# A token tower, state-space layer and quantized feed-forward: summing the states with accumulating transposes, on longer rings

### What is the reference?

```python
h = h0
x = layernorm(h)                                   # (B, 512, 192)
bc = x @ W_bc; B_sel, C_sel = bc[..., :16], bc[..., 16:]
delta = softplus(x @ W_dt @ W_dtp + b_dt)
delta = delta * rsqrt(mean(delta * delta) + 1e-6) * rms_scale
delta = soft_clamp(delta, 0.0001, 10.0)
half = 0.5 * delta[..., None] * A
A_bar = (1 + half) / (1 - half)
B_bar = sqrt(delta)[..., None] * B_sel[:, :, None, :] / (1 - half)
Bx = B_bar * (0.5 * (x + x_prev))[..., None]
all_h = scan(h_t = A_bar_t * h_(t-1) + Bx_t)       # 192 x 16 states per token
y = sum(C_sel[:, :, None, :] * all_h, -1)
h = h + y + D_param * x                            # "h1"
h = h + ffn(layernorm(h))
```

### What was edited?

Summing: each scanned and weighted tile e is now transposed block by block into PSUM, with accumulation over the groups, so that tokens are on partitions and no fold matrix, copy or final turn is needed. A reduction on VectorE adds the three banks' pairs of states to h1. The skip terms and the start terms (s times kappa, made on ScalarE) are added by products with the identity. GpSimd's part of w is four `tensor_scalar` products, one per block of 128 tokens, with one number per token (partition), in place of one spread product. The abar ring grows from 8 to 12 and the e ring from 9 to 12; w is built three groups ahead and not two; the skip terms, the second sequence's setup, the feed-forward steps and the quantization are placed later. The two down products of the first sequence move behind the loop. Softplus takes max(x, min(ln(1 + exp x), 60)) and has one ScalarE step less per sequence.

```diff
-    VR, WR, AR, ER, CR = 3, 4, 8, 9, 4
-    CHUNK = 256
+    VR, WR, AR, ER, CR = 3, 4, 12, 12, 4
+    AHEAD, SUM_LAG = (12, 9), 8
...
-        W_ALL_BY_POOL = (1, 2)
+        W_ALL_BY_POOL = (1, 2, 3)
+        W_AHEAD = 3
...
         def write_w_state(eng, group, a):
             b, g = divmod(group, GROUPS)
-            return eng.tensor_tensor(w[:, group % WR, :, :, a], s[b][:, :, :].rearrange("p j (q d) -> p j q d", q=TG),
-                                     bc[b][:, :, 2 * g + a:2 * g + a + 1].unsqueeze(3).broadcast_to([P, JB, TG, DH]), ALU.mult)
+            for j in range(JB):
+                last = eng.tensor_scalar(w[:, group % WR, j, :, a], s[b][:, j, :].rearrange("p (q d) -> p q d", q=TG),
+                                         bc[b][:, j, 2 * g + a:2 * g + a + 1], None, ALU.mult)
+            return last
...
-                if group == 1:
-                    skip_terms(0)
+                if group == 4:
+                    scaled_input(1)
                 if group == 5:
-                    scaled_input(1)
-                if group == GROUPS:
-                    skip_terms(1)
-                if group == GROUPS + 2:
+                    skip_product(0)
+                if group == 6:
+                    skip_sum(0)
+                if group == GROUPS + 4:
                     rstd_of_h1()
...
             def softplus(b):
-                    last = nc.scalar.activation(part, pre[b][:, a, 0:2 * D], ACT.Abs)
+                    last = nc.scalar.activation(part, pre[b][:, a, 0:2 * D], ACT.Exp)
                 last.then_inc(soft_log, 1)
-                act.wait_ge(soft_log, 3 * b + 1)
-                nc.scalar.activation(soft[b][:, :, :], soft[b][:, :, :], ACT.Exp, scale=-1.0).then_inc(soft_log, 1)
...
             def make_h1(b, half):
-                dve.wait_ge(rest_done, b + 1)
-                dve.wait_ge(y_turned, 2 * b + half + 1)
-                nc.vector.tensor_tensor(acc[b][:, part, :], e_ps[:, 2 + half, 0:2 * D].rearrange("p (j d) -> p j d", j=2),
-                                        skip[b][:, part, :], ALU.add).then_inc(h1_done, 1)
+                dve.wait_ge(summed, TILES * (b + 1))
+                nc.vector.reduce_sum(acc[b][:, part, :].rearrange("p j (q d) -> p q j d", q=TG), y_half(half),
+                                     axis=AXX).then_inc(h1_done, 1)
...
-                if k == SCALED_AT:
-                    scale_first(0)
-
-            weigh_states(BATCH * GROUPS - 1)
+
             make_h1(LAST, 0)
             make_h1(LAST, 1)
...
+            scale_first(0)
             dve.wait_ge(xqT_mm, 1)
...
-            def add_up(tile, high, start, stop, cols):
-
-                half = slice(high * DH, (high + 1) * DH)
-                return nc.tensor.matmul(e_ps[half, tile % TG // 2, cols], fold[:, :], e[:, tile % ER, cols],
-                                        start=start and cols.start == 0, stop=stop, skip_group_check=True)
+            def add_up(tile):
+                group, r = divmod(tile, TG)
...
+                for j in range(JB):
+                    last = nc.tensor.matmul(e_ps[:, r, j * P:(j + 1) * P], e[:, tile % ER, j * P:(j + 1) * P], ident[:, :],
+                                            start=(g == 0 and j == 0), stop=(g == GROUPS - 1 and j == JB - 1), is_transpose=True,
                                             skip_group_check=True)
+                last.then_inc(summed, 1)
+
+            def add_rows(rows):
+                for q in range(TG):
+                    nc.tensor.matmul(y_part(q, 0), ident[:, :], rows[:, :, q * DH:(q + 1) * DH], start=False, stop=False,
+                                     skip_group_check=True)
...
-            add_pair_up(BATCH * GROUPS - 2)
-            add_pair_up(BATCH * GROUPS - 1)
-            add_thirds_up(BATCH * GROUPS - 2)
-            keep_clock(4, wq1_lo)
-            turn_y(LAST)
+            for tile in range(BATCH * TILES - SUM_LAG, BATCH * TILES):
+                if tile == BATCH * TILES - TG:
+                    add_skip(LAST)
+                add_up(tile)
+            down_first(0)
+            down_first(1)
             keep_clock(48, wq1_lo)
             turn_xq_half(0)
```

More of the change, by code:

```diff
@@ L187, in lm_tower_kernel @@
         s = each("s", [P, JB, D])
-        acc = each("acc", [P, JB, D])
-        skip = each("skip", [P, JB, D])
+        acc, skip, start_terms = lnd, soft, lnd
         w = sb("w", [P, WR, JB, TG, 2, DH])
@@ L216, in lm_tower_kernel @@
         junk = xq_raw
-        y_rows = [lnd[b][:, :, :].rearrange("p j d -> p (j d)")[:, 0:S] for b in range(BATCH)]
         lnd_wide = up[:, 0:FC // 2, :].rearrange("p c t -> p (c t)").rearrange("p (j q a d) -> p j q a d", j=JB, q=TG, a=2)
@@ L220, in lm_tower_kernel @@
         busy = quiet.bitcast(bf16)
-        h1b, y = xsum, xn
+        h1b, y = skip, xn
         banks = ctx.enter_context(nc.psum_tensor("banks", [P, VR + 1 + JB, 512], f32))
@@ L305, in lm_tower_kernel @@
         weighed_by_dve = sem("weighed_by_dve")
[L306 to L310, removed]
+        summed = sem("summed")
+        start_done = sem("start_done")
         h1_done = sem("h1_done")
@@ L341, in turned, with alone @@
         def turned(b, q):
-            return (pre[0][:, 0, :], pre[0][:, 1, :], side)[q] if b == 0 else (pre[1][:, 0, :], side, pre[1][:, 0, :])[q]
+            return (pre[0][:, 0, :], pre[0][:, 1, :], side)[q] if b == 0 else side
+        def alone(group):
+            return group >= GROUPS + 4
         def own_bank(group):
-            return pre[1][:, 1, :] if group % 2 and group != GROUPS + 1 else v_ps[:, TG - 1, :]
+            return pre[1][:, 1, :] if group % 2 and not alone(group) else v_ps[:, TG - 1, :]
         def before_in_bank(group):
-            return (GROUPS if group == GROUPS + 1 else GROUPS + 1) if group in (GROUPS + 1, GROUPS + 2) else group - (
-                4 if group == GROUPS + 3 else 2)
+            return group - 1 if alone(group - 1) else group - 2
         def v_bank(tile):
@@ L357, in v_bank, with y_part, y_half @@
             return own_bank(group) if r == TG - 1 else v_ps[:, r, :]
-        def y_of(j):
-            return e_ps[:, 2 + j // 2, (j % 2) * D:(j % 2 + 1) * D]
+        def y_part(q, a):
+            return e_ps[:, q, :].rearrange("p (j a d) -> p j a d", j=JB, a=2)[:, :, a]
+        def y_half(half):
+            return e_ps[:, 0:TG, half * S // 2:(half + 1) * S // 2].rearrange("p q (j a d) -> p q j d a", j=JB // 2, a=2)
         def up_bank(c):
-            return pre[1][:, 0, :] if c % 2 else side
-        W_ALL_BY_POOL = (1, 2)
+            return pre[1][:, 1, :] if c % 2 else side
+        W_ALL_BY_POOL = (1, 2, 3)
+        W_AHEAD = 3
         def by_act(group):
@@ L391, in lm_tower_kernel, with sums_last @@
         ROUND_BY_ACT = (3, 4)
+        def sums_last(half):
+            return (side, pre[0][:, 1, :])[half][:, 0:2 * D]
         def of_half(half):
@@ new lines, in lm_tower_kernel @@
+        MAKE_H1_AT, STATISTICS_AT, SHIFT_H1_AT, QUANT_H1_AT, ROUND_H1_AT, XQ_AT = 8, 9, 11, 12, 13, 14
+        UP_AT, SCALE_AT = (15, 16, 17, 18, 19, 20), (18, 21)
+        QUANT_AT, ROUND_AT = (19, 22), (20, 23)
+        FRONT_AT = {("act", -10): (("copy_xsum", 0), ("copy_xsum", 1), ("sum_squares", 1)),
+                    ("act", -4): (("clamp_last", 1),),
+                    ("act", 0): (("load_logarithms", 1), ("log_delta_last", 1), ("square_root", 1), ("load_gelu", 1)),
+                    ("act", 13): (("copy_lndT", 0),),
+                    ("act", 15): (("copy_lndT", 1),),
+                    ("act", 17): (("copy_lndT", 2),),
+                    ("act", 20): (("weigh_start", 0),),
+                    ("act", 26): (("weigh_start", 1),),
+                    ("dve", 0): (("softplus", 1), ("sum_bc_last", 1), ("weigh_soft", 1)),
+                    ("pe", 12): (("turn_lnd_last", 0),),
+                    ("pe", 14): (("turn_lnd_last", 1),),
+                    ("pe", 16): (("turn_lnd_last", 2),),
+                    ("pe", 24): (("add_start", 0),),
+                    ("pe", 28): (("add_skip", 0),),
+                    ("pe", 38): (("add_start", 1),)}
@@ L611, in first_result @@
                 pool.wait_ge(scaled, half + 1)
+                pool.wait_ge(h1b_done, 1)
                 part = slice(half * JB // 2, (half + 1) * JB // 2)
                 pool.tensor_tensor(y[0][:, part, :], y[0][:, part, :], h1b[0][:, part, :], ALU.add).then_inc(y_done[0], 1)
-            for group in W_ALL_BY_POOL:
+            for group in W_ALL_BY_POOL[:-1]:
                 build_w(group)
             rms_of_delta(1)
+            build_w(W_ALL_BY_POOL[-1])
             for group in range(BATCH * GROUPS):
-                ahead = group + 2
+                ahead = group + W_AHEAD
                 if W_ALL_BY_POOL[-1] < ahead < BATCH * GROUPS:
                     build_w(ahead)
-                if group == 1:
-                    skip_terms(0)
+                if group == 4:
+                    scaled_input(1)
```

(151 more changed lines are left out.)

48 lines of the change are left out of this document (11 added, 37 removed).

### What did one profiled run look like?

The page is one execution under the profiler, slowest core; times in us unless marked ns, Lnnn a source line. Parts: engine busy times, 40 slices in busy tenths (PEclk is TensorE's granted clock), DMA queues, the critical chain, the costliest instruction groups (busy, mean ns, idle before and its releaser), DMA issues.

```text
span 186.5 us, 2974 instructions; the slowest of 8 cores (181.0 to 186.5 us)
## 1 busy us (share of the span) xinstructions
PE 162.9 (87%) x1049; PEld 118.1 (63%) x1049; DVE 134.0 (72%) x277; ACT 111.8 (60%) x222; POOL 97.6 (52%) x95
## 2 busy tenths in 40 slices
PE   7987899999799595599999999399999849999971
PEld 3546387667389593578777777377665647687441
DVE  6437518999995996067999895919755995556394
ACT  2002502269779899968558876484889951135870
POOL 6780002402009799974789999883972252432000
PEclk9999655899999969579999999859999996999997
DMA  3435810006100010110111211020110000100102
GB/s 99 56 25 153 236 38 0 0 7 191 39 7 0 0 58 2 60 56 0 60 48 65 56 60 56 0 58 1 58 58 0 0 5 0 42 4 0 42 0 84
DMA packets 8019, 8.05 MB, mean 43 GB/s; under 512 B 2802, under 2 KB 5348, under 8 KB 8004
## 3 DMA queue, kind: packets, MB, share of 16 engines
q1 hardware_dynamic: 7460, 7.82, 14.4%
q0 software_dynamic: 256, 0.03, 0.9%
q10 hardware_dynamic: 288, 0.01, 0.1%
HBM read 7.00 MB, written 0.85 MB: 42 GB/s over the span
## 4 chain that ended last, share of the span: by engine, by line
PE 58%; DVE 17%; ACT 10%; POOL 7%; issue 6%; DVEq 0%; POOLq 0%; ACTq 0%
PE banks L1484 20%; PE banks L1491 13%; PE banks L1318 4%; PE banks L1313 4%; PE banks L1337 3%; POOL e L589 2%; DVE e L1190 2%; POOL w L383 2%; PE banks L1593 2%; PE banks L1552 1%; PE banks L1373 1%; PE banks L1551 1%; POOL rstd L538 1%; DVE up L1296 1%; ACT L667 1%
## 5 line engine op out<-in xcount | busy, mean ns | idle before, releaser
L1484 PE MATMUL banks<-bidiag,w 128*128 128x129 f32 (+1 forms) x384 | 55.6, 300 | 12.1 <-DVE e L1190 5.0
L1484 PEld LDWEIGHTS banks<-bidiag,w 128*128 128x128 f32 x384 | 50.2, 209 | 20.9 <-issue 12.0
L589 POOL TENSOR_TENSOR e<-e,c_wide 128x512 f32<-128x512 f32 x32 | 40.6, 1278 | 23.0 <-DVE e L1190 22.9
L1190 DVE TENSOR_TENSOR_SCAN e<-banks,abar 128x512 f32<-128x512 f32 x32 | 38.7, 1210 | 12.7 <-PE banks L1484 12.6
L383 POOL TENSOR_TENSOR w<-s,bc 128x768 f32<-128x768 f32 x17 | 25.1, 1482 | 10.3 <-ACT bc L711 10.3
L1491 PE MATMUL banks<-e,fold 128*64 128x256 f32 x192 | 28.0, 421 | 0.0
L1190 DVE TENSOR_TENSOR_SCAN banks<-banks,abar 128x512 f32<-128x512 f32 x16 | 19.4, 1211 | 2.1 <-PE banks L1484 2.0
L804 ACT ACTIVATE w<-s,bc 128x192 f32<-128x192 f32 x52 | 19.2, 442 | 0.0
L1491 PEld LDWEIGHTS banks<-e,fold 128*64 128x64 f32 x192 | 12.7, 146 | 7.5 <-issue 2.3
L536 POOL TENSOR_SCALAR rstd<-mv 128x4 f32<-128x4 f32 x4 | 0.8, 194 | 27.3 <-DVE mv L948 17.7
L1313 PE MATMUL banks<-up 128*128 128x256 bf16 x102 | 14.9, 304 | 0.0
(11 more groups left out here) (229 smaller groups left out, 272.1 us busy)
## 6 DMA issues: line engine op xcount, KB each, us to landing
c_wide<-c_rows SPq DMA_DIRECT2D x32, 128.0 KB, 2.9
out_h<-xn SPq DMA_DIRECT2D x4, 192.0 KB, 2.0
w2raw<-in_ffn_w2T SPq DMA_DIRECT2D x1, 576.0 KB, 7.8
e<-in_var_ids SPq DMA_DIRECT2D x2, 256.0 KB, 3.5
wraw_lo<-in_ffn_w1T SPq DMA_DIRECT2D x1, 384.0 KB, 3.5
aa_row<-in_alpha_a SPq DMA_DIRECT2D x1, 384.0 KB, 6.5
wraw_hi<-in_ffn_w1T SPq DMA_DIRECT2D x1, 192.0 KB, 3.7
feat<-in_tok_table,tok_sb POOLq DMA_INDIRECT x8
```

The lines of the kernel that those rows point to most:

```text
L589: pool.tensor_tensor(e[:, tile % ER, :], e[:, tile % ER, :], c_wide[:, group % CR, :], ALU.mult).then_inc(weighed_by_pool, 1)
L1190: nc.vector.tensor_tensor_scan(e[:, tile % ER, :] if r < TG - 1 else v_bank(tile), v_bank(tile), abar[:, tile % AR, :], 0.0, ALU.add, ALU. ...
L1484: last = nc.tensor.matmul(v_bank(tile)[:, j * P:j * P + cols], w[:, group % WR, j, r].rearrange("p a d -> p (a d)"), bidiag[:, 0:cols], st ...
```

### What were the times without the change?

| | |
|---|---|
| time, median of 3 runs | 188.79 us (187.7 to 189.69) |
| profiled execution | 188.31 us, span of its slowest core 186.5 us |
| spans of the 8 cores | 181.0 to 186.5 us |
| TensorE busy | 162.9 us (87%) |
| VectorE busy | 134.0 us (72%) |
| ScalarE busy | 111.8 us (60%) |
| GpSimd busy | 97.6 us (52%) |
| products with w on TensorE (L1484) | 384 records, 300 ns mean |
| folding on TensorE (L1491) | 192 records, 28.0 us busy |
| scan on VectorE (L1190) | 48, 1.21 us each |
| GpSimd's part of w (L383) | 17, 1482 ns each |
| GpSimd's products with C (L589) | 32, 1278 ns each |

### What did the forecast say?

TensorE was taken to bound the loop's steady stretches, with gaps from GpSimd, ScalarE and a turn between batches. Savings of 13.5 us less costs of 5.3 gave 8.2 us off 188.8: 180.5 us, range 174.5 to 187.

### Faster or slower?

Slower: a run takes 12.2% more time than it did.

The changed kernel takes 211.01 us (median of 4 runs, 209.63 to 213.11) against 188.25 us for the kernel before beside it: a ratio of 1.122, 95% interval 1.108 to 1.137. It is 22.8 us slower, where 180.5 us had been forecast. In some executions the cores of one die are granted a lower clock than the others and the time is longer; the medians and their ranges here are of all runs of a kernel, while the ratios, and the differences between two kernels, leave such executions out.

A forecast was written before the change was run, and what follows sets the result against it.

The forecast's parts named there:

- the price of the four products: GpSimd's part of w: much of the old 1.48 us may be overhead again; 1 us either way, charged as 1 us slower.
- The pause between the sequences: Copy and turn of y, TensorE working 3.36 of 6.30 us: should shrink to two reductions, about 3 us less.
- The transposes: Summing in the loop: an accumulating transpose costs what a plain one does, four in 0.44 us; 48 tiles save 3.1 us.
- The row additions: Three in the loop, on the cost side: about 2.3 us, estimated from the 256-column fold rows.
- TensorE bounds the steady stretch: Loop of 48 scans: TensorE sets the steady pace, while GpSimd, ScalarE and a turn between batches open gaps.
- The early gain of about 4 us: First 17.5 us, TensorE working 11.21: w three groups ahead, twelve abar slots and later skip terms return about 4 us.
- the exponential less: Chain ahead of the loop: one ScalarE exponential of 0.85 us leaves it, counted as 0.9 us off.
- the filler of 48 products: At the end, 5.24 us behind the second down product, which waits for VectorE: costs about 4 us, 2 net of short summing.
- The two down products of the first sequence, counted as 2.5 us out of the loop: The first batch's down products leave the loop, about 2.5 us less.
- The rival: TensorE looks idle and gets the lower clock through much of the loop: about 198 us; slower by over 1% given 0.09.

### Why was the prediction wrong?

**The cause.** GpSimd's four `tensor_scalar` products with one number per token are slow by themselves: 775 ns for 192 numbers, 2.98 us for a state, where the spread product of all 768 took 1.48 us. GpSimd's work grew from 97.6 to 126.3 us, one group of tiles kept it busy for 5.4 us, and it set the pace of the loop in place of TensorE. With only the spread product put back, the changed kernel took 190.9 us and not 211.0, a ratio of 1.016 to the kernel before and not 1.122: about 21 of the 22.8 us. With only the four products put into the kernel before, that went from 186.8 to 200.1 us. With four products kept but made two-input products (509 ns each), the changed kernel took 192.6 us: it is the operation and not the cutting in four that costs most of it.

**The step that failed: the price of the four products.** The prediction took a product of four numbers with a number per token, 0.31 us, as the nearest row, held that most of the old 1.48 us might be overhead again, and charged 1 us for the whole kernel. Four times the fixed part alone is 1.24 us, which left 0.24 us for 4 x 188 more numbers; at 775 ns a product those take (775 - 310) / 188 = 2.5 ns each. Over 18 states that is 18 x 1.5 = 27 us more on GpSimd. No row showed this operation at any size but a tiny one, so a sum could have named a bound. The nearest rate is that of two-input products, 2.16 ns a number, as one of 384 numbers took 1000 ns and one of 768 took 1830 ns in the kernel before. It gives an estimate of 0.31 + 188 x 2.16 ns = 0.72 us, close to what was measured. The range did not use it. The term that was put at 1 us came to about 21 us.

The Trainium skill, GPSIMD Engine Reference, section 3.1, puts a `tensor_tensor` operation at about 2.6 cycles an element by the read port that both inputs share, and the best tight loop at 1.8 cycles, at 1.2 GHz. From 2.6 cycles one estimates 2.17 ns, and the 2.16 ns of this trace agrees where both inputs are full. Where the second input is one number spread over many it does not: 1473 ns for 768 numbers and 509 ns for 192 make 1.67 ns a number. By the 1.8 cycles one would estimate 192 x 1.5 ns = 0.29 us and a fixed part for an operation that reads one wide input; this trace does not bear that out for a product with a number per token, which took longer (775 ns) than a two-input product of the same shape (509 ns).

**Where the time went, tile by tile.** Times of core 1 in us, counted from its first scan, and from the start of the last scan to the end:

| kernel | 17th scan | 30th scan | 48th, the last | rest |
|---|---|---|---|---|
| before | 35.1 | 52.9 | 98.4 | 27.4 |
| before, with the four products | 37.6 | 58.1 | 111.5 | 28.3 |
| changed | 30.4 | 57.9 | 119.5 | 30.5 |
| changed, small steps of the layer norm earlier | 30.0 | 57.4 | 110.6 | 30.8 |
| changed, spread product back | 30.6 | 50.1 | 98.7 | 29.1 |
| the same, small steps earlier | 30.7 | 50.1 | 95.5 | 30.6 |
| the same, filler ahead of the second down product | 30.5 | 49.9 | 95.3 | 27.2 |

**The order on GpSimd made it worse.** The same four products cost 13 us on the old schedule and 21 us on the new. In both, GpSimd reaches the small steps of h1's layer norm late, and VectorE's queue has the step that needs them ahead of the scans: VectorE stood 3.9 us there before, 11.6 us with the four products in the kernel before, and 15.4 us in the changed kernel, where the new order puts one more group of 5.4 us ahead of these steps. From the 30th scan to the last the four products cost 7.9 us on the old schedule (53.4 against 45.5) and 13.0 on the new (61.6 against 48.6). With those steps one group earlier and the four products kept, that stretch took 53.2 us, and the kernel 203.1 us in place of 211.0.

**The pause between the sequences did not shrink by 3 us.** The prediction saw the copy and turn of y go, and two reductions come, and left out the quantization of h1 behind them. In the kernel before, VectorE stood 3.9 us in front of it; with the change and the spread product it stood 4.25 us and TensorE 4.50 us. With the steps earlier as well, VectorE waited 0.45 us, and the kernel took 184.85 us in a single run. Even then the 30th to the last scan took 45.4 us, as against 45.5 before. In that stretch of every changed kernel VectorE also stands for ScalarE's scaling of the feed-forward's inner numbers, 9.0 us or more in two waits, against 2.1 us before. No run takes this away, so whether it is what holds the rest of the gain stays open.

**TensorE's part and the gap at the start.** The transposes cost what was forecast: four in 0.44 us at full clock where nothing waits. The products with w beside them fell from 0.99 to 0.89 us a tile on top, so a tile saved 0.17 us and not 0.07. The row additions had been priced too low: one took 1.3 us at full clock, so three in the loop are 3.9 us and not 2.3. That TensorE bounds the steady stretch held with the spread product back, where it was busy 29.00 of 29.00 us, with GpSimd as full; with the four products it failed, and TensorE worked 20.63 of 26.00 us while GpSimd worked all of it. The early gain of about 4 us was won in every changed kernel: on core 1 the 17th scan came 4.4 to 5.1 us sooner after the first. Whether the exponential less brings the first scan forward is not shown. The median core began its scans at 55.1 us and not 56.7, but at 55.5 us also in the kernel before with the four products, which has the exponential, and the cores of one run differ by some 5 us.

**The end.** That the filler of 48 products would wait for VectorE was right, and its size was near: forecast about 4 us, and 3.2 us were won by taking the wait away. The two down products of the first sequence, counted as 2.5 us out of the loop, take 0.99 us each at the end, and the sum had no term for that. With the spread product, the earlier steps, and the filler ahead of the second down product, the stretch from the last sum to the end went from 27.35 to 24.00 us (22.6 in the kernel before), and the kernel took 181.8 us, ratio 0.965 (0.955 to 0.975) to the kernel before. So the rest of the change, taken together, is worth having; what was added to it hid that. What the transposed sums and the longer rings bring each by itself was not measured.

**The rival.** The strongest way to a slower kernel had been named as the lower granted clock through transposes. The clock did fall, to 0.65 in the standstill of core 1, in which TensorE was busy for 1.61 of 15.5 us. Between 118 and 135.5 us, with transposes in every tile, it was 1.00. Earlier, from 58 to 92 us, it was 0.85 to 0.90 on the cores of the changed kernel, and 0.85 to 0.95 on those of the kernel before, so the transposes made little difference there. With the spread product back and the transposes kept, about 21 of the 22.8 us were gone.

### What carries over to other kernels?

Before an operation is exchanged on GpSimd, look for a row of that very operation at that size; if there is none, take the per-number rate of the nearest large one as the bound, and ask what the engine's slack in the steady stretch can absorb. When one engine is relieved, read the busy time of the next one in the same window: here GpSimd stood at 28.85 of 34 us before, and had no slack left with the change even when its cheap product was put back. Compare two kernels by work done since the loop began, and not by the same clock times, as the cores begin it up to 5 us apart. Small steps that another engine's queue waits for belong ahead of an engine's large ones, and a filler belongs ahead of the work that has to wait.

### What did the runs show of the hardware?

On GpSimd a float32 product with one number per token (`tensor_scalar`, 128 x 192) took 775 ns on average (median 764 ns), with VectorE idle as well as busy, and a product of the same shape with the number spread as a second input (`tensor_tensor`) 509 ns on average (median 496 ns). One spread product of 128 x 768 took 1.47 us. A transpose that accumulates in PSUM costs TensorE no more than a plain one: four of 128 x 128 in float32 in 0.44 us at full clock, as before. Eight records of products with w took 0.89 us beside such transposes, and 0.99 us on average beside the fold products of 256 columns.
